# Self-attention of a decoder layer: q and k as two float32r parts, two heads side by side in halves of the array, stacks in a ring of four blocks, V resident, loops unrolled

**Profile.** How to read it: one execution, slowest core, us unless ns; L and a number is a source line. 1 busy time by engine, 2 the same in 40 slices (tenths; PEclk the granted TensorE clock), 3 DMA queues, 4 the chain that set the end, 5 groups by cost and what they waited for, 6 DMA issues and landing times. The chain is left out here.

```text
span 859.8 us, 16037 instructions
## 1 busy us (share of the span) xinstructions
PE 734.0 (85%) x4303; PEld 391.4 (46%) x4304; DVE 579.9 (67%) x1070; ACT 481.4 (56%) x947; POOL 208.9 (24%) x308
## 2 busy tenths in 40 slices
PE   5566899999999999999999989999960699999920
PEld 4442123333333332333323745555760699999920
DVE  4669888888888888888812747774675355555536
ACT  6544177777777777777797755555630122222226
POOL 5450250000000000000010235443067123323333
PEclk9798599999999999999999999999965799999975
DMA  7697706051331505000053000000724122222244
GB/s 216 172 207 243 124 2 100 27 87 39 62 62 30 94 25 85 15 26 26 26 154 118 1 1 1 1 2 4 244 81 153 51 74 68 67 73 73 64 148 167
DMA packets 72420, 69.00 MB, mean 80 GB/s; under 512 B 9958, under 2 KB 61792, under 8 KB 72256
## 3 DMA queue, kind: packets, MB, share of 16 engines
q1 hardware_dynamic: 67072, 58.68, 27.8%
q0 software_dynamic: 3408, 9.34, 3.0%
q10 hardware_dynamic: 1904, 0.53, 0.3%
HBM read 45.36 MB, written 23.18 MB: 80 GB/s over the span
## 5 line engine op out<-in xcount | busy, mean ns | idle before, releaser
L687 ACT ACTIVATE xt<-psum 128x512 f32<-128x512 f32 x512 | 277.4, 601 | 107.7 <-PE psum L1345 97.1
L874 DVE TENSOR_REDUCE stat<-psum 128x1 f32<-128x1024 f32 x256 | 301.8, 1217 | 49.0 <-PE psum L1292 48.9
L1292 PE MATMUL psum<-big 96*128 (+1 forms) x512 | 162.0, 400 | 19.5 <-DVE stat L874 15.0
L1345 PE MATMUL psum<-big 99*128 (+1 forms) x512 | 170.7, 384 | 0.3 <-ACT xt L687 0.3
L1356 PE MATMUL psum<-xt,v_ring 128*32 128x512 f32 x1024 | 136.4, 605 | 0.5 <-ACT xt L687 0.5
L1345 PEld LDWEIGHTS psum<-big 99*128 (+1 forms) x512 | 48.7, 97 | 147.5 <-ACT xt L687 54.6
L515 POOL TENSOR_TENSOR mparts<-stat,minus_one 128x16 bf16<-128x16 f32 x16 | 3.9, 245 | 335.5 <-DVE stat L874 335.5
L1292 PEld LDWEIGHTS psum<-big 96*128 (+1 forms) x512 | 46.7, 100 | 83.6 <-DVE stat L874 34.8
L777 ACT COPY xt<-psum 128x256 f32<-128x256 f32 x39 | 14.5, 372 | 120.9 <-PE psum L1606 120.9
L1618 PEld LDWEIGHTS psum<-xt,v_ring 128*128 128x128 f32 x624 | 77.3, 195 | 3.7 <-issue 1.8
L1618 PE MATMUL psum<-xt,v_ring 128*128 128x128 f32 x624 | 77.8, 279 | 1.1 <-ACT xt L777 0.6
(11 more groups left out here) (190 smaller groups left out, 883.9 us busy)
## 6 DMA issues: line engine op xcount, KB each, us to landing
big<-qk_parts SPq DMA_DIRECT2D x96, 128.0 KB, 5.5
v_ring<-v_heads SPq DMA_DIRECT2D x16, 512.0 KB, 3.9
big<-in_L_ffn_W SPq DMA_DIRECT2D x16, 512.0 KB, 8.0
xt<-x_sorted SPq DMA_DIRECT2D x39, 129.0 KB, 2.1
qk_parts<-big SPq DMA_DIRECT2D x12, 384.0 KB, 2.5
v_heads<-big SPq DMA_DIRECT2D x16, 256.0 KB, 7.5
big<-y_token SPq DMA_DIRECT2D x6, 512.0 KB, 8.2
x_ext<-in_x SPq DMA_DIRECT2D x4, 512.0 KB, 8.4
```

The lines of the kernel that those rows point to most:

```text
L687: nc.scalar.activation(probs[:, kt % 2 * G + h, :], psum[:, st_bank(i, q if last else None), :], ACT.Exp, scale=SCALE).then_inc(exp_done, 1)
L874: nc.vector.reduce_max(stat[:, q, i:i + 1], sm_tile(slot), AX).then_inc(sm_free, 1)
L1292: mm = pe.matmul(psum[:, 2 * slot + c, :], stack_ap(q_stack, n, slice(0, STACK), h, q * HALF + t * P, P), stack_ap(k_stack, n, slice(0, ST ...
L1345: pe.matmul(psum[:, st_bank(i, q if last else None), :], stack_ap(k_stack, n, slice(0, STACK + 3), h, kt * P, P), stack_ap(q_stack, n, sli ...
```

**Starting point.**

| what | value |
|---|---|
| time, median of 3 runs | 863.42 us (861.68 to 864.23) |
| profiled execution | 861.6 us, span 859.8 us |
| mean granted TensorE clock | 0.928 |
| busy in the span | TensorE 734.0 us, VectorE 579.9, ScalarE 481.4, GpSimd 208.9 |
| 250 to 350 us (steady self-attention) | TensorE 98.56 us busy, VectorE 82.49, ScalarE 75.26, clock 1.00 |
| 80 to 120 us | TensorE 35.09 of 40 us busy, VectorE 35.38, ScalarE 12.46, clock 0.66 |
| first maximum matmul | 51.21 us |
| first score matmul | 102.36 us |
| last value matmuls of self-attention | 470.30 us |
| two float32 products of 128 rows x 256 columns, one after the other (L1490) | 1.03 us |

**Computes.**

```python
q = split_heads(_binlinear(x, Wq, bq))      # alpha_o * sign(W) @ x + b
k = split_heads(_binlinear(x, Wk, bk))
v = split_heads(_binlinear(x, Wv, bv))
att = jnp.einsum('bhtd,bhsd->bhts', q, k) * scale
att = jax.nn.softmax(att, axis=-1)
y = jnp.einsum('bhts,bhsd->bhtd', att, v)
...
x = _layernorm(x + _binlinear(y, Wp, bp))
x = _layernorm(x + cross_attention(x, ctx, mask))
x = _layernorm(x + mixture_of_experts(x))   # 8 experts, top 2
```

**Modification.**

- q and k are kept as two float32r parts (high and rest); a stack has 48 rows (q: high, high, rest; k: rest, high, high) and two rows for the shift. Two heads lie at rows 0 and 64, and each pair of heads is computed by two matmuls in the two row halves of the array, into two banks.
- The stacks are a ring of four blocks; block n + 3 is loaded when block n - 1 is through.
- A maximum tile covers 512 keys of two heads instead of 1024 keys of one; a further VectorE operation takes the larger of the two halves.
- V stays on chip (`v_res`) with its column of ones, copied there by ScalarE.
- The order ahead of the first score is new: the projections of block 0 come first, half of V and the turning of the other weights come between the maxima of unit 1, and the split of the second batch is done by ScalarE and GpSimd.
- All units are unrolled; the last two use three score banks as the others do.

```diff
-    STACK = 6 * DH
+    STACK = 3 * DH
+    SHIFTED = STACK + 2
+    SLOTS = 4
+    STAGED = 6
...
-        qk_parts = dram("qk_parts", (2, 3, B, C, T), BF16)
-        v_heads = dram("v_heads", (BLOCKS, T, G * 32), F32)
+        qk_parts = dram("qk_parts", (2, 2, B, C, T), F32)
...
-                for m, stack, parts in ((0, q_stack, (0, 0, 0, 1, 1, 2)), (1, k_stack, (0, 1, 2, 0, 1, 0))):
+                for m, parts in ((0, (0, 0, 1)), (1, (1, 0, 0))):
                     for j, part in enumerate(parts):
-                        sp.dma_start(stack_block(stack[DH * j:DH * (j + 1)], n).rearrange("d (h t) -> d h t", h=G),
-                                     by_block[m, part, bass.ds(n, 1)].rearrange("o d h t -> (o d) h t")).then_inc(stack_loaded, 16)
+                        for s in range(2):
+                            row = 64 * s + DH * j
+                            sp.dma_start(stacks[row:row + DH, n % SLOTS, m].bitcast(F32), by_block[m, part, n, s]
+                                         ).then_inc(stack_loaded[n % SLOTS], 16)
...
+            for j in range(8, 16):
+                pool.wait_ge(late_kept, j - 7)
+                pool.wait_ge(hi_done, j + 1)
+                nc.gpsimd.tensor_tensor(stage[:, j % STAGED, 1], resid[:, j % 2], stage[:, j % STAGED, 0].bitcast(F32),
+                                        ALU.subtract).then_inc(late_lo, 1)
...
+                nc.vector.reduce_max(out_, psum[:, 2 * (k % 2):2 * (k % 2) + 2, :], AX).then_inc(sm_free, 1)
+                if i == TILES - 1:
+                    dve.wait_ge(sm_free, k + 1)
+                    nc.vector.tensor_tensor(peak[:, v % 2], stat[:, v % 2, 0], stat[:, v % 2, 1], ALU.max).then_inc(maxed, 1)
...
+            def max_tile(v, i):
+                k, p, t, c = max_slot(v, i), i // 8, i // 2 % 4, i % 2
...
+                for s in range(2):
+                    rows_ = slice(64 * s, 64 * s + STACK)
+                    mm = pe.matmul(psum[:, 2 * (k % 2) + s, :], stacks[rows_, n % SLOTS, 0, p, t0:t0 + P],
+                                   stacks[rows_, n % SLOTS, 1, p, c * 512:(c + 1) * 512], start=True, stop=True)
                 mm.then_inc(sm_ready, 1)
...
+            def scores(u, kt, p):
+                n, q = u // 2, u % 2
+                i = kt * G + 2 * p
+                if i == 0:
+                    pe.wait_ge(rows_loaded[q], n * 32 + 32)
+                e = entry_of(i) - 2
+                if e >= 0 or u >= 1:
+                    pe.wait_ge(exp_done, u * 32 + (e if e < OT_ENTRY else e - 1) + 1)
+                if e - 1 <= OT_ENTRY <= e and u >= 1:
+                    pe.wait_ge(normed, u)
+                for s in range(2):
+                    rows_ = slice(64 * s, 64 * s + SHIFTED)
+                    mm = pe.matmul(psum[:, st_bank(i + s), :], stacks[rows_, n % SLOTS, 1, p, kt * P:(kt + 1) * P],
+                                   stacks[rows_, n % SLOTS, 0, p, q * HALF:(q + 1) * HALF], start=True, stop=True)
+                mm.then_inc(st_ready, 1)
...
+            for i in range(TILES):
+                max_tile(0, i)
+                if i % 2 == 1:
+                    project_qk(8 + i // 2)
+            for i in range(TILES):
+                if i == AHEAD:
+                    shift_tile(0)
+                max_tile(1, i)
+                if i % 2 == 1 and i < 8:
+                    project_v(4 + i // 2)
...
+            for u in range(UNITS):
+                maxima = u + 2 < UNITS
+                for kt in range(TB):
+                    if u + 1 < UNITS and kt == 2:
+                        shift_tile(u + 1)
...
+                    scores(u, kt, 0)
                     if maxima:
+                        max_tile(u + 2, 2 * kt)
+                    scores(u, kt, 1)
+                    if maxima:
+                        max_tile(u + 2, 2 * kt + 1)
                     if kt >= 1:
+                        values(u, kt - 1)
+                    elif u >= 1:
+                        values(u - 1, TB - 1)
+                    if kt == 1 and u >= 1:
+                        out_tile(u - 1, OT_BANK)
```

More of the change, by code:

```diff
@@ L287, in ot_bank, with entry_of @@
[L287 to L298, removed]
+        def entry_of(i):
+            return i if i < OT_ENTRY else i + 1
@@ L326, in store_parts @@
             def store_parts(j):
[L327 to L340, removed]
@@ L368, in load_v @@
[L368 to L379, removed]
@@ L381, in _ @@
[L381 to L409, removed]
+            parts_there(8)
+            parts_there(12)
+            move_rows(0)
+            for u in range(UNITS - 1):
+                n = u // 2
+                if u % 2 == 0 and 1 <= n and n + 3 < BLOCKS:
+                    sp.wait_ge(pv_done, 16 * n)
+                    load_stacks(n + 3)
+                move_rows(u + 1)
@@ L677, in copy_o, with exps @@
                 nc.scalar.copy(o_sb[:], psum[:, O_BANK, :]).then_inc(o_copied, 1)
-            def exps(n, q, first=False, last=False):
-                u = n * 2 + q
+            def exps(u):
                 for kt in range(TB):
@@ L683, in exps @@
                         i = kt * G + h
[L684 to L687 removed]
+                        act.wait_ge(st_ready, (u * 32 + i) // 2 + 1)
+                        if h == 0 and u * 8 + kt >= 2:
+                            act.wait_ge(pv_done, u * 8 + kt - 1)
+                        nc.scalar.activation(probs[:, kt % 2 * G + h, :], psum[:, st_bank(i), :], ACT.Exp,
                                              scale=SCALE).then_inc(exp_done, 1)
[L689 to L691 removed]
+                    if kt == 0 and u >= 1:
+                        if u >= 2:
                             act.wait_ge(turned, u - 1)
                         copy_o(u - 1)
[L695 to L701 removed]
+            for u in range(UNITS):
+                exps(u)
             act.wait_ge(turned, UNITS - 1)
@@ L837, in _, with rest @@
                 x_rest(k, k % 2, (k - 2) // 2)
+            def rest(j):
+                o, m = j // 4 % 2, j // 2 % 2
+                dve.wait_ge(hi_done, j + 1)
+                if j == 0:
+                    dve.wait_ge(ld_bias, 5 * 16)
+                    dve.wait_ge(alpha_there, 1)
+                nc.vector.tensor_scalar(resid[:, j % 2], psum[:, 4 + j % 4, :], alpha[:, 2 * m + o:2 * m + o + 1],
+                                        bias_col[:, m, o:o + 1], ALU.mult, ALU.add).then_inc(t_kept, 1)
+                dve.wait_ge(t_kept, j + 1)
+                nc.vector.tensor_tensor(stage[:, j % STAGED, 1], resid[:, j % 2], stage[:, j % STAGED, 0].bitcast(F32),
+                                        ALU.subtract).then_inc(lo_done, 1)
+            for j in range(4):
+                rest(j)
+            for k in range(6, 10):
+                x_rest(k, k % 2, (k - 2) // 2)
+            for j in range(4, 8):
+                rest(j)
             row_scale(2, 2)
@@ L905, in _ @@
-            start = own[0]
-            def unit_dve(n, q, first=False):
-                u = n * 2 + q
-                for kt in range(TB):
-                    if kt == 2:
-                        if not first:
-                            if not (isinstance(n, int) and n == 0):
-                                dve.wait_ge(normed, u - 1)
-                            normalise(n if q else n - 1, 1 - q, u - 1, ot_bank(), u + (start - 1))
-                            dve.wait_ge(rows_stored, u * 16)
-                        shift_row(1 - q, sm_index(u, MT_POS), sm_slot(q, MT_POS))
-                    for i in (2 * kt, 2 * kt + 1):
-                        row_max(q, i, sm_index(u, max_pos(i)), sm_slot(q, max_pos(i)), u + 1)
@@ L921, in _ @@
-            unit_dve(0, 0, first=True)
-            unit_dve(0, 1)
-            with dve.Fori(1, BLOCKS - 1) as n:
-                unit_dve(n, 0)
-                unit_dve(n, 1)
-            dve.wait_ge(normed, UNITS - 3)
-            normalise(BLOCKS - 2, 1, UNITS - 3, ot_bank(0), start + UNITS - 3)
-            dve.wait_ge(rows_stored, 16 * (UNITS - 2))
-            shift_row(1, sm_index(UNITS - 2, 0), sm_slot(0, 0))
-            dve.wait_ge(normed, UNITS - 2)
-            normalise(BLOCKS - 1, 0, UNITS - 2, ot_bank(1), start + UNITS - 2)
+            for i in range(TILES):
+                row_max(0, i)
@@ new lines, in _ @@
+            for i in range(TILES):
+                if i == AHEAD:
+                    shift_row(0)
+                row_max(1, i)
+                if i == TILES - 1:
+                    dve.wait_ge(b_folded, 1)
+                    dve.wait_ge(ld_rows, 16)
+                    nc.vector.tensor_tensor(bias_row[:, 1, :], bias_row[:, 1, :], psum[:, 5, 0:C], ALU.add).then_inc(folded, 1)
+            for u in range(UNITS - 2):
+                for i in range(TILES):
+                    if i == MT_POS:
+                        if u >= 1:
+                            normalise(u - 1, OT_BANK)
+                        shift_row(u + 1)
+                    row_max(u + 2, i)
```

(168 more changed lines are left out.)

392 lines of the change are left out of this document (170 added, 222 removed).

**Effect.** The kernel now needs 2.9% more time.

The changed kernel takes 883.77 us (median of 4 runs, 880.71 to 893.59) against 862.55 us before (median of 4): ratio 1.029, 95% interval 1.021 to 1.037. It is slower. A repeat gave 1.029 again (1.024 to 1.035).

The account below looks back on a forecast made before the run. TensorE was taken to bound the steady stretch. From 863 us, 18 us for 14 units and 14 us ahead of the first score gave 831, stated as 828 us since the loop may run closer to VectorE's bound; range 800 to 852.

Parts of the forecast that it names:

- Step 1: Steady units: TensorE bounds them at 2.83 us a key tile; four pairs for eight products cut its share to 2.03 us.
- The rival that they run one after the other: Steady units: pairs not side by side, 2.95 us a key tile, 14 us more over 14 units; chance of slower 0.08.
- Step 2: Steady units: a loop through three score banks takes 2.67 us a key tile, a unit 22.2 us; 14 units save 18 us.
- the further 3 us taken off: Steady units: the loop may run closer to VectorE's bound, so 828 us was said instead of 831.
- Step 3: Ahead of the first score: VectorE's split operations move to ScalarE and GpSimd, V's memory round trip goes; 14 us saved.
- Step 4: Last two units: they lose their ring of five banks and gain the pairs; difference nothing.
- Step 5: Whole kernel: pairs run one after the other, unrolled stream and larger transfers eat the earlier start and 3 us; 880 us, slower 0.08.

**Why the prediction was wrong.**

**The outcome.** The forecast was 828 us (800 to 852) and 883.8 us were measured: the kernel became 2.9% slower, not 4% faster. The main cause is a loop between TensorE and ScalarE through three score banks. A pair of heads needs two free banks of three, so TensorE may start one only when the exponential before last, of the pair ahead of it, is done. In the 14 steady units the loop took back all that the pairs save (2.86 us a key tile, 2.83 before). In the last two units, where the kernel before had five banks, it made the stretch longer: 48.5 us at full clock against 38.4 us, and 62.2 us where the clock fell too. With five banks put back there alone the stretch took 37.6 us and the ratio to the kernel before fell from 1.029 to 1.007; with the steady loop shortened by moving one matmul pair the 14 units fell from 333 to 307 us. The second cause is the order of SyncE's queue ahead of the first score: with that altered alone the kernel took 862.2 us (851.1 to 867.2 us), ratio 0.99 to 1.005. With all three mended it took 818.2 us, ratio 0.948, so the pairs do pay once the three losses are gone.

**Step 1: TensorE binds the steady units and pairs cut its work. Right.** The trace after shows TensorE 84 us busy of 100, where it was 99. Pairs do run side by side: the two products start within 0.01 us of each other and cost TensorE 0.34 us together, less than two of 0.24 us. The rival that they run one after the other was wrong.

**Step 2: the loop sets the pace at 2.67 us a key tile, 18 us saved in 14 units. The mechanism was right, the size wrong.** The loop was named: second score pair, maximum, values, next first pair, its exponential, and the next pair may start. The term that was mis-sized most is the pair. It was priced at 0.24 us, the distance of single full-height float32r products; in the trace after the next matmul starts 0.34 us after a pair. The loop holds two of them (score pair and maximum), 0.67 us and not 0.48. The part from the next pair to its freed bank was 1.19 us and not 1.12 (a pair's first exponential starts 0.54 us after it and not 0.42), the values 1.00 and not 1.07. Sum 2.86 us. The difference to 2.67 us, over 8 key tiles and 14 units, is 21 us, the whole miss of this step; the further 3 us taken off because the loop might run closer to VectorE's bound had no measured term behind them. The kernel before had so little slack above that number (0.16 us) that a 0.10 us error in one small term, which the loop holds twice, turned an 18 us gain into a 2.4 us loss. The Trainium skill, "TensorEngine Tiling (Array Packing)", section "PSUM Bottleneck", says that tiling speeds up TensorE but not the evacuation of PSUM, which may become the bottleneck. This case agrees in the kind of limit: the exponential that frees a bank lies in the loop. It differs in the quantity: ScalarE was busy only 76 us of 100 in the steady units, so what binds there is the latency of one pair and one exponential in the loop, not ScalarE's rate. The rate bound only in the last two units with five banks, where ScalarE was busy 10.00 of 10 us.

**Step 3: the early stretch gains 14 us. Wrong, it lost 5.9 us.** The forecast counted what VectorE is relieved of, which is true: with the queue's order altered alone the first score came at 78.5 us, 24 us earlier than before the change (a part of it by the clock, which was at 1.2 GHz for 12 us of that stretch against 36 us before the change). It didn't follow the staging buffer. Six places must be stored before they can be reused, and 32 DMA issues (17.5 us of SyncE's queue) stood ahead of the store that ScalarE waited for, which itself took 13.0 us to land. ScalarE waited 25.8 us in one piece, TensorE 18.3 us behind it.

**Step 4: the last two units lose five banks, gain the pairs, come out even. Wrong, they lost 23.8 us in the profiled execution.** The loop of step 2 was not applied to the one stretch where nothing else fills it, and the loss of the banks was set even with a gain of the pairs. Both terms were off. At full clock a key tile takes 2.62 us, where five banks allowed 1.97 us: 10 us for two units. And the pairs had nothing to give there: with five banks put back the stretch took 37.6 us against 38.4 us before the change, since ScalarE, with an exponential every 0.49 us, was busy 10.00 of 10 us in a window of either. The rest of the loss, 13.7 us, is the clock: 1.2 GHz for 37.6 us in the profiled execution. Executions with the same code in this stretch took 48.5, 55.3, 58.8 and 62.2 us where the clock was at 1.2 GHz for 0, 17.0, 27.4 and 37.6 us. The executions of the changed kernel spread over 13 us, those before over 4 us, which fits a part that comes and goes. On the clock, the Trainium skill, "TensorE: Matmul & The Clock Gate", Part 1, says that the throttled state is the default and activity releases it. The traces agree so far: in the last two units the clock fell only where TensorE had waits, and with five banks there it held 2.4 GHz. But one execution with the same waits, of the kernel with only the queue's order altered, kept 2.4 GHz. So what the lower clock costs is shown, and what makes it fall stays open.

**Step 5: the strongest way to a slower kernel.** It was put at 880 us, near the time measured by chance, for a reason that the trace refutes: it needed pairs one after the other. The unrolled stream costs nothing that shows: unrolled key tiles ran at 1.97 us with five banks, as those before the change did.

**What to carry to other kernels.**

When a change makes the busiest engine faster, work out the loop of waits through the buffers with durations that hold for the new instruction, and ask how far it is from the present pace; if the distance is less than the doubt of one term, buy slack first (another bank, or independent work moved from inside the loop into its wait). A pair that waits for two buffers of three leaves the other engine one buffer of work. Follow each staging buffer to the store that frees it, and through the queue that the store stands in: loads that nobody needs yet belong behind it.

**What the runs showed of the hardware.**

- What two float32r products of 512 columns in row halves of the array cost depends on what follows them. A maximum pair behind which another maximum pair follows costs 0.24 us, as much as a single full-height product; a score pair ahead of a maximum or of another score pair costs 0.34 us; a score pair ahead of the values (four products in column groups) costs 0.43 us, where a single bf16 score cost 0.31 us there and 0.22 us elsewhere. So the two products overlap; where the rest of the price comes from isn't shown.
- TensorE's clock fell in the same place to a different extent in executions of one kernel (62.2 and 58.8 us for the changed kernel, 55.3 and 48.5 us in kernels whose code there is the same). Times of a stretch with waits need more than one profile.
- ScalarE's exponentials of 512 columns last 0.60 us by their records, but where work is ready they follow each other every 0.49 us, in the steady units as in the last two. Four of them fill 1.96 us, which is the whole key tile of the last two units with five banks.
